# Keeping the index, target, attribute and feature tiles of the first two quads of each conv in SBUF

### Which function is being tuned?

```python
h = silu(edge_features @ W_fc1 / sqrt(NEF))
w = h @ W_fc2 / sqrt(RN)
e0, e1 = h0[edge_src], h1[edge_src]          # gather from the table of the pass before
y0, y1 = edge_attr[:, :1], edge_attr[:, 1:]
m0a = w0 * e0 * y0
m0b = w3 * einsum('eui,ei->eu', e1, y1) / sqrt(3.0)
m1a = (w1 * e0)[:, :, None] * y1[:, None, :]
m1b = w2[:, :, None] * (e1 * y0[:, :, None])
ns = segment_sum(concat([m0a, m0b]), edge_dst)
nv = segment_sum(concat([m1a, m1b]), edge_dst)
# the sums go through W_l2 and are added to the node's own part; then x = layernorm(x + ...)
```

### What does the change do?

Six tiles are added that live for the whole kernel. SyncE fills them at the end of its work in edge layer 0: target rows, from-indices, to-indices and attributes of quads 0 and 1, and their features with 12 and with 16 columns. In each conv, SyncE issues no loads for these two quads, and GpSimd, VectorE and TensorE read the added tiles in the first turn, without a wait on a load. From the second turn on, loads go to the same tiles as before, and the counts that are waited for are lower by those of the two quads.

```diff
--- before.py
+++ after.py
@@ -192,6 +192,7 @@
         msg_ready, msg_copied = sem("msg_ready"), sem("msg_copied")
         hit_done, slot_steps = sem("hit_done"), sem("slot_steps")
         out_ready, out_copied, scattered = sem("out_ready"), sem("out_copied"), sem("scattered")
+        heads_loaded = sem("heads_loaded")
         block = ctx.enter_context(nc.Block(no_gpsimd_drain=True))
 
         def tile(i, k):
@@ -260,6 +261,14 @@
             tile_turns(sp, step)
             sp.dma_start(last_acc[PADDED:ACC_ROWS, :].rearrange("(p r) c -> p (r c)", p=P),
                          w["zeros"][:, 0:2 * last_width]).then_inc(zeroed, 16)
+            for c in range(2):
+                sp.dma_start(w["head_row"][:, c, :], dram["dst_row"][c:c + 1, :].to_broadcast([P, QUAD])).then_inc(heads_loaded, 16)
+                sp.dma_start(w["head_from"][:, c, :], dram["from1"][c * P:(c + 1) * P, :]).then_inc(heads_loaded, 16)
+                sp.dma_start(w["head_to"][:, c, :], dram["to1"][c * P:(c + 1) * P, :]).then_inc(heads_loaded, 16)
+                sp.dma_start(w["head_attr"][:, c, :, :].rearrange("p t k -> p (t k)"), dram["attr4"][c * P:(c + 1) * P, :]).then_inc(heads_loaded, 16)
+            for nf in (12, 16):
+                sp.dma_start(w[f"head_features{nf}"][:, :, :].rearrange("f c e -> f (c e)"), dram[f"features{nf}"][:, 0:2 * QUAD]).then_inc(heads_loaded, 16)
+            sp.wait_ge(heads_loaded, 16 * 10)
             sp.wait_ge(zeroed, 16 * (TURNS + 1))
 
         @block.gpsimd
@@ -582,30 +591,34 @@
             sp.sem_clear(range(min(spent), max(spent) + 1))
 
             def load_from_index(i, c):
-                if isinstance(i, int) and 2 * i + c >= QUADS:
+                if isinstance(i, int) and not 2 <= 2 * i + c < QUADS:
                     return
                 c, i = c % 2, i + c // 2
                 q = 2 * i + c
-                need(sp, index_loaded, 16 * q)
+                need(sp, index_loaded, 16 * (q - 2))
                 sp.nop(nofuse=True)
                 for j in (2 * c, 2 * c + 1):
                     need(sp, gathered[j], 32 * i)
                     sp.nop(nofuse=True)
                 sp.dma_start(from_index[:, c, :], dram["from1"][bass.ds(q * P, P), :]).then_inc(index_loaded, 16)
 
+            def load_quad(i, c):
+                if isinstance(i, int) and i == 0:
+                    return
+                q = 2 * i + c
+                need(sp, pair_done, 2 * q - 2)
+                sp.nop(nofuse=True)
+                need(sp, hid_ready, q - 1)
+                sp.nop(nofuse=True)
+                sp.dma_start(target_row[:, c, :], dram["dst_row"][bass.ds(q, 1), :].to_broadcast([P, QUAD])).then_inc(loaded[c], 16)
+                sp.dma_start(to_index[:, c, :], dram["to1"][bass.ds(q * P, P), :]).then_inc(loaded[c], 16)
+                sp.dma_start(attr[:, c, :, :].rearrange("p t k -> p (t k)"), dram["attr4"][bass.ds(q * P, P), :]).then_inc(loaded[c], 16)
+                sp.dma_start(features[:, c, :], dram[f"features{nf}"][:, bass.ds(q * QUAD, QUAD)]).then_inc(loaded[c], 16)
+
             def turn(i):
                 for c in range(2):
-                    q = 2 * i + c
-                    need(sp, pair_done, 2 * q - 2)
-                    sp.nop(nofuse=True)
-                    need(sp, hid_ready, q - 1)
-                    sp.nop(nofuse=True)
-                    sp.dma_start(target_row[:, c, :], dram["dst_row"][bass.ds(q, 1), :].to_broadcast([P, QUAD])).then_inc(loaded[c], 16)
-                    sp.dma_start(to_index[:, c, :], dram["to1"][bass.ds(q * P, P), :]).then_inc(loaded[c], 16)
-                    sp.dma_start(attr[:, c, :, :].rearrange("p t k -> p (t k)"), dram["attr4"][bass.ds(q * P, P), :]).then_inc(loaded[c], 16)
-                    sp.dma_start(features[:, c, :], dram[f"features{nf}"][:, bass.ds(q * QUAD, QUAD)]).then_inc(loaded[c], 16)
+                    load_quad(i, c)
                     load_from_index(i, c + 1)
-            load_from_index(0, 0)
             turns(sp, turn)
 
         @block.gpsimd
@@ -616,11 +629,12 @@
                 j, i = j % 4, i + j // 4
                 c, r = j // 2, j % 2
                 need(pool, pair_done, 4 * i + j - 3)
-                pool.wait_ge(index_loaded, 16 * (2 * i + c + 1))
+                need(pool, index_loaded, 16 * (2 * i + c - 1))
+                index = w["head_from"] if isinstance(i, int) and i == 0 else from_index
                 for t in range(2):
                     pool.nop(nofuse=True)
                     pool.indirect_dma_start(rows[:, j, t, :], None, table,
-                                            bass.IndirectOffsetOnAxis(ap=from_index[:, c, 2 * r + t:2 * r + t + 1], axis=0)
+                                            bass.IndirectOffsetOnAxis(ap=index[:, c, 2 * r + t:2 * r + t + 1], axis=0)
                                             ).then_inc(gathered[j], 16)
 
             def scatter(i, j):
@@ -694,12 +708,13 @@
                 c, r, s = j // 2, j % 2, j % 2
                 n = 4 * i + j
                 chain.start(n)
-                dve.wait_ge(loaded[c], 64 * (i + 1))
+                head = isinstance(i, int) and i == 0
+                need(dve, loaded[c], 64 * i)
                 need(dve, pair_done, n)
                 need(dve, z_ready, n - 1)
                 need(dve, scattered, 32 * (n - 3))
-                mine = to_index[:, c, 2 * r:2 * r + 2]
-                pair_row = target_row[:, c, 2 * P * r:2 * P * (r + 1)]
+                mine = (w["head_to"] if head else to_index)[:, c, 2 * r:2 * r + 2]
+                pair_row = (w["head_row"] if head else target_row)[:, c, 2 * P * r:2 * P * (r + 1)]
                 nc.vector.tensor_scalar(same_a[:, s, :], pair_row[:, 0:P], mine[:, 0:1], None, ALU.is_equal)
                 nc.vector.tensor_scalar(same_b[:, s, :], pair_row, mine[:, 1:2], None, ALU.is_equal)
                 if find:
@@ -718,7 +733,7 @@
                 else:
                     nc.vector.tensor_copy(slot[:, j, :], w["slots"][:, bass.ds(2 * n, 2)])
                 dve.wait_ge(gathered[j], 32 * (i + 1))
-                y = attr[:, c, 2 * r:2 * r + 2, :]
+                y = (w["head_attr"] if head else attr)[:, c, 2 * r:2 * r + 2, :]
                 e0 = rows[:, j, :, 0:NS]
                 e1 = rows[:, j, :, NS:D].rearrange("p t (k u) -> p t k u", k=3)
                 y1 = y[:, :, 1:4].unsqueeze(3)
@@ -756,8 +771,9 @@
                 c, i = c % 2, i + c // 2
                 q = 2 * i + c
                 need(pe, silu_done, q)
-                pe.wait_ge(loaded[c], 64 * (i + 1))
-                nc.tensor.matmul(p_hid[0:hidden, :], w[pre + "fc1"][:, :], features[:, c, :], start=True, stop=True).then_inc(hid_ready, 1)
+                need(pe, loaded[c], 64 * i)
+                given = w[f"head_features{nf}"] if isinstance(i, int) and i == 0 else features
+                nc.tensor.matmul(p_hid[0:hidden, :], w[pre + "fc1"][:, :], given[:, c, :], start=True, stop=True).then_inc(hid_ready, 1)
 
             def edge_weights(i, j):
                 if isinstance(i, int) and 4 * i + j >= PAIRS:
@@ -1383,7 +1399,9 @@
                                 ("mask", [P, 2, 2 * P], F32), ("spare", [P, 2], I32), ("eps", [P, 1], F32), ("ident4", [P, NV], F32),
                                 ("l0_out_a", [P, D], F32), ("l0_out_b", [P, D], F32),
                                 ("l0_bias", [P, D], F32), ("l0_w2", [P, 2, D], F32),
-                                ("seen", [P, 2 * PAIRS], F32), ("z_target", [P, 2 * PAIRS], F32), ("slots", [P, 2 * PAIRS], I32)):
+                                ("seen", [P, 2 * PAIRS], F32), ("z_target", [P, 2 * PAIRS], F32), ("slots", [P, 2 * PAIRS], I32), ("head_row", [P, 2, QUAD], I32), ("head_from", [P, 2, 4], I32),
+                                ("head_to", [P, 2, 4], I32), ("head_attr", [P, 2, 4, 4], F32),
+                                ("head_features12", [12, 2, QUAD], F32), ("head_features16", [16, 2, QUAD], F32)):
             w[name] = ctx.enter_context(nc.sbuf_tensor("w_" + name, shape, dt))
         prepare(nc, w, dram, bases)
         first_pass(nc, w, dram["x_segments"], bases[0])
```

### What does the profiler show before the change?

How to read it: one execution, slowest core, us unless ns; L and a number is a source line. 1 busy time by engine, 2 the same in 40 slices (tenths; PEclk the granted TensorE clock), 3 DMA queues, 4 the chain that set the end, 5 groups by cost and what they waited for, 6 DMA issues and landing times. The chain is left out here.

```text
span 7451.2 us, 170366 instructions
## 1 busy us (share of the span) xinstructions
PE 6401.4 (86%) x42254; PEld 5370.9 (72%) x42254; DVE 5171.7 (69%) x18665; ACT 3642.2 (49%) x10102; POOL 4710.2 (63%) x3930
## 2 busy tenths in 40 slices
PE   8999999999999888888889888888889888888800
PEld 7788888888888666666678677677678677676700
DVE  4699999999989666666679444444479444444479
ACT  2577777777789222222279322222279322222255
POOL 2466666666622788888822688888822688888811
PEclk9999999999999898898899888999999888889855
DMA  7533333333377444444467444444467444444477
GB/s 258 149 72 74 72 72 74 76 72 74 67 247 257 79 72 73 73 72 72 71 217 262 101 74 75 75 74 76 72 220 262 98 74 74 75 74 76 72 253 271
DMA packets 693126, 866.76 MB, mean 116 GB/s; under 512 B 241147, under 2 KB 481503, under 8 KB 693047
## 3 DMA queue, kind: packets, MB, share of 16 engines
q0 software_dynamic: 363776, 514.66, 34.3%
q1 hardware_dynamic: 328982, 350.86, 16.8%
q10 hardware_dynamic: 288, 0.33, 0.0%
HBM read 446.67 MB, written 418.76 MB: 116 GB/s over the span
## 5 line engine op out<-in xcount | busy, mean ns | idle before, releaser
L780 PE MATMUL c_p_z<-s_c_same_b,s_c_mid 128*128 128x256 f32 x3528 | 1314.9, 460 | 329.3 <-DVE s_c_mid L744 326.9
L633 POOL DMA_INDIRECT base<-s_c_out,s_c_slot x784 | 1287.4, 1642 | 278.4 <-issue 237.1
L661 ACT COPY s_c_zt<-c_p_z 128x768 f32<-128x768 f32 x588 | 469.6, 799 | 2015.4 <-PE c_p_z L781 2015.4
L622 POOL DMA_INDIRECT s_c_rows<-table,s_c_from_index x1176 | 1183.9, 1007 | 373.5 <-issue 355.7
L336 ACT ACTIVATE a_prod<-a_tb,a_attr 128x160 f32<-128x160 f32 x3136 | 935.1, 409 | 185.6 <-PE a_tb L462 183.9
L793 PE MATMUL c_p_out<-w_c_out,s_c_zt 128*128 128x160 f32 (+3 forms) x7056 | 1005.9, 296 | 2.3 <-ACT s_c_out L672 1.7
L780 PEld LDWEIGHTS c_p_z<-s_c_same_b,s_c_mid 128*128 128x128 f32 x3528 | 628.6, 223 | 499.3 <-DVE s_c_mid L744 457.7
L291 POOL DMA_INDIRECT base<-a_out,a_slot x392 | 675.8, 1724 | 476.8 <-ACT a_out L324 377.7
L793 PEld LDWEIGHTS c_p_out<-w_c_out,s_c_zt 128*128 128x128 f32 x7056 | 968.7, 205 | 2.9 <-ACT s_c_out L672 2.0
L781 PEld LDWEIGHTS c_p_z<-s_c_same_a,s_c_mid 128*128 128x128 f32 x3528 | 798.0, 226 | 144.9
L725 DVE TENSOR_TENSOR s_c_dv<-s_c_rows,s_c_attr 128x192 f32<-128x192 f32 x588 | 212.1, 361 | 860.1 <-DMA s_c_rows<-table,s_c_from_index 854.0
(11 more groups left out here) (152 smaller groups left out, 15569.6 us busy)
## 6 DMA issues: line engine op xcount, KB each, us to landing
s_n_src<-base SPq DMA_DIRECT2D x392, 320.0 KB, 3.0
base<-s_n_bout POOLq DMA_DIRECT2D x294, 320.0 KB, 2.5
table<-s_n_tout POOLq DMA_DIRECT2D x294, 320.0 KB, 3.0
s_c_target_row<-dst_row SPq DMA_DIRECT2D x294, 256.0 KB, 3.0
acc<-w_zeros SPq DMA_DIRECT2D x49, 648.0 KB
s_n_agg<-acc SPq DMA_DIRECT2D x98, 324.0 KB, 3.6
f_src<-x_segments SPq DMA_DIRECT2D x98, 320.0 KB, 4.1
base<-f_bout POOLq DMA_DIRECT2D x98, 320.0 KB, 3.9
```

The costliest lines, as they stand in the source:

```text
L622: pool.indirect_dma_start(rows[:, j, t, :], None, table, bass.IndirectOffsetOnAxis(ap=from_index[:, c, 2 * r + t:2 * r + t + 1], axis=0)). ...
L633: pool.indirect_dma_start(acc, bass.IndirectOffsetOnAxis(ap=slot[:, j % 4, t:t + 1], axis=0), out[:, j % 2, t, :], None, compute_op=ALU.ad ...
L661: nc.scalar.copy(zt[:, j % 2, :, :].rearrange("p k e -> p (k e)"), p_z[j % 2][:, 0:6 * P]).then_inc(z_copied, 1)
L780: nc.tensor.matmul(z, mid[:, s, 1, k, :], same_b[:, s, :], start=True, stop=False)
```

### How fast was the old version?

| | |
|---|---|
| median of 3 runs | 7449.4 us (7447.79 to 7456.48) |
| profiled execution, own time | 7452.97 us |
| its span | 7451.2 us |
| mean granted TensorE clock | 0.916 |
| busy PE / DVE / POOL / ACT | 6401.4 / 5171.7 / 4710.2 / 3642.2 us |

### Did it help?

Change in run time: -0.23%.

| | before | with the change |
|---|---|---|
| median of 17 runs each | 7448.41 us | 7431.56 us (7426.87 to 7435.74) |
| ratio | | 0.9977 (0.9971 to 0.9984) |
| span of the profiled execution | 7451.2 us | 7431.7 us |

The kernel is 0.23% faster, 16.9 us by the medians. That is past the lower end of the range (7433). It is clear that it became faster; whether by more than 0.2% the interval leaves open. In time the interval says 12 to 22 us. One of the 17 runs before took 7713.5 us, in a slower state of the chip; the ratio leaves it out, and without it the median before is 7448.3 us.

A forecast was written before the change was run, and what follows sets the result against it. The prediction took each conv's start to be bound by its first loads, then a steady 6.6 us per pair; 3 x (3.2 to 4.0) = 9.6 to 12 us saved, forecast 7439.5 us, range 7433 to 7447.

The forecast's parts named there:

- the head start: Start of each conv: 3.2 to 4.0 us sooner, kept through the steady pace, 9.6 to 12 us over three convs.
- The loads of the first turn stand on the path: Conv start behind the barrier: nothing computes while the first pair waits for index and feature loads.
- The first gather starts 2.4 us sooner: GpSimd in the first conv: with indices resident, the first gather starts near 2435.3 instead of 2437.65.
- The first edge-weight product on VectorE gains 3.2 us: Conv start, where gathers and matmul meet: the product comes near 2440.4 instead of 2443.66.
- given back at the second pair: Second pair of each conv: gathers of 1.02 us and more set the start, leaving 2.4 us per conv, 7442 us.
- a slightly longer period of the ring of buffers: Steady part of the convs: 0.04 us more on each of 588 pairs outweighs the gain, about 7463 us.
- the full sum: Three conv starts together: 3 x (3.2 to 4.0) = 9.6 to 12 us, or 0.13 to 0.16%.
- The fill costs nothing: Tail of edge layer 0: ten added loads behind SyncE's last zero store at 2003.23 should cost nothing.
- Nothing outside the starts changes: Rest of the kernel: no gain counted; the convs' steady pace, 6.6 us per pair, is not touched.

### Why the forecast had the direction and the place, but too small a size

The main cause of the measured gain is the start of each conv. From the last store of the node pass to `base`, the nodes' own part, to TensorE's first message sum it was 15.7, 16.0 and 15.9 us and became 11.7 us in each: 12.7 us of the measured 16.9. Each start came back in a second trace to 0.1 us, and with the six tiles filled but unread the starts stayed at 15.8 to 16.1 us. Two steps of the forecast failed: it sized the head start too small (9.9 us where 12.7 were measured), and it put everything outside the starts at nothing, where some 4 us are.

- *The loads of the first turn stand on the path, since nothing else runs.* Right. Before, the hidden layer's matmul began 8.1 to 8.4 us after the last `base` store, released by the features load; now 4.0 us, released by the start of the block.
- *The first gather starts 2.4 us sooner.* Too high. Against the last store of the table it came 1.8 us sooner (from 5.9 to 4.1 us), because GpSimd began 0.66 us later than TensorE (2432.67 against 2432.01). The forecast took SyncE's first issue as the moment at which all engines start.
- *The first edge-weight product on VectorE gains 3.2 us.* Nearly right: 11.9 us after the last store of the table before, 8.4 after, 3.45 sooner.
- *The conv's head start is between 3.2 (what VectorE's product gains) and 4.0 us, 9.6 to 12 us in all; the number forecast takes 9.9.* This term was undersized. TensorE's first sum came 4.1 to 4.4 us sooner, 12.7 us in all. What sets it is TensorE's own queue (hidden layer, edge weights, second hidden layer, second edge weights), which moved by all of the 4.1 to 4.4 us that the features' wait had cost: from the hidden layer's matmul to the first sum it is 7.6 to 7.7 us in every start before and after. With the change the first message was done at 2439.02 (2438.81 plus 0.21) and the sum began only at 2439.66, when the second edge weights were through; before, at 2445.69 and 2446.94. VectorE's product is not on that path as long as the gathers come early too. Two kernels with one part of the change each show this: with only the features resident the starts gained 1.2, 2.7 and 2.9 us, and TensorE waited 1.59 us for a message whose rows came late; with only the from-indices resident they gained 0.4 to 0.7 us, and VectorE waited 1.73 us for the edge weights. Each part alone runs into the other's wait, so the whole (12.7 us) is more than the sum of the two (8.2).
- *Some of it may be given back at the second pair, 7442 us, or a slightly longer period of the ring of buffers may give back more, 7463 us.* Neither happened. From first sum to last scatter the three convs took 3847.9 us before and 3848.3 after. The gathers named as the threat take less than was read from the first one (1.02 us and more): over the first conv before they took 0.94 to 1.22 us, with a median of 0.98. The number forecast, 7439.5, lay near halfway between the case of 7442 and the full sum; it should have stood at the full sum or a little past it.
- *The fill costs nothing.* Right: the ten loads were issued by 2006 us, 41 us ahead of the next stage, and the kernel with filled and unread tiles was not slower (ratio 0.9997, 0.9988 to 1.0006).
- *Nothing outside the starts changes.* The forecast had no term for it. This step failed as far as the runs show, and with it the range: the 12.7 us of the starts alone would have given 7435.7 us, inside the range forecast, 7433 to 7447. The other 4.2 us of the 16.9 are not at the starts (another 1.0 us of the distance to the forecast is its base, 7449.4 from three runs, where 17 gave 7448.4). They are not firm: the interval of the measured gain, 12 to 22 us, still holds the 12.7, and a repeat of both kernels gave 15.6 us by the medians. With the tiles allocated or filled and no other change, three comparisons gave medians 2.5, 3.8 and 5.0 us lower, each with an interval that holds no difference. The fill is not needed for it: in the trace of the changed kernel 3.55 us had been gained before the first added load was issued. In the last pass 1.5 us or more are gone in both traces of the changed kernel and in none of the others. The cause is open: moved tiles, and the place of the program's instructions, were not separated further.

The Trainium skill, "DMA: Bandwidth & Descriptors", section "Anatomy of one DMA — SWDGE (gpsimd) path", puts the fixed cost of a DMA that GpSimd issues at about 2.0 us, most of it the receipt of the write. The small loads here are issued by SyncE, and the trace of the kernel before has nearly the same for them: from the end of the issue of the first index load (2435.27 plus 0.33) to the gather it released (2437.65) there are 2.05 us. How much of it is the receipt no run here shows.

### To carry to other kernels

Where a stage starts cold behind a barrier, its small first loads can cost their full latency plus their place in the issue order (here 4 us from the first issue to the data of the fifth load), and data that is the same in every stage can be fetched once under an earlier one. Follow both chains from the barrier to the first instruction that joins them, and count a chain's whole head start when the other comes early enough; here one chain's wait taken out alone gained 6.8 us or 1.4 us, both together 12.7 us. For gains of a few tenths of a per cent, leave room in the range for some us from parts that were not touched.

### What was not expected of the hardware?

The last pass has the same instructions in all kernels, but not the same pace. Its stores of the result, from the view of one line, in the kernel with filled unread tiles, then in the two traces of the changed kernel:

```profile
L1264 POOL DMA_DIRECT2D result<-s_n_xn x98: 542/542/628, 7115.2 to 7446.1; - x98
```

```profile
L1271 POOL DMA_DIRECT2D result<-s_n_xn x98: 539/542/628, 7099.4 to 7428.8; - x98
```

```profile
L1271 POOL DMA_DIRECT2D result<-s_n_xn x98: 539/539/626, 7100.5 to 7429.9; - x98
```

From the first store to the last it is 330.9 us in the one and 329.4 in both of the other, with the tiles at the same places; the five other traces, of the kernel before and of those with other parts of the change, have 330.9 to 331.2 us. The difference grows evenly over the pass, which speaks for the program and not the moment as its source; what in the program makes it was not tried.

TensorE's clock also came back sooner behind the first start, but this cannot be put down to the change. The stretches of the kernel before and then of the changed one (us; busy us of PE, PEld, DVE, ACT, POOL with counts; granted clock; DMA share; GB/s):

```profile
2447.00:2451.00 4.00, 4.00 (x14) 3.46 (x13) 3.09 (x15) 0.00 (x0) 0.73 (x1) 0.50 0.18 42
2451.00:2455.00 4.00, 4.00 (x26) 3.85 (x26) 3.77 (x18) 1.60 (x2) 0.00 (x0) 0.91 0.27 75
```

```profile
2436.00:2440.00 4.00, 4.00 (x9) 2.19 (x8) 3.24 (x14) 0.60 (x1) 3.08 (x4) 0.50 0.22 59
2440.00:2444.00 4.00, 3.87 (x19) 3.21 (x18) 3.86 (x19) 0.80 (x1) 2.33 (x3) 0.84 0.28 68
```

Before, the clock was still at half (1.2 GHz) in the stretch that ends 11.7 us after the first matmul (2439.26), in which TensorE was busy throughout; with the change it was at 0.84, a mean of half and full (2.4 GHz), in the stretch that begins 8.0 us after it (2432.01). In this conv the first scatter came 1.2 us sooner against the first sum, in the second trace of the change 1.1 us; in the other two convs it did not. In the second start of the changed kernel (first matmul at 4125.10) the granted clock was still 0.50 up to 4137.1, 12.0 us behind it. And with only the from-indices resident, whose first matmul starts nearly as late as before, it was already 0.78 in the microsecond from 2448.03, 9.0 us behind the first matmul (2439.03), and the first scatter came 1.5 us sooner. So the return of the clock varies by 3 us and more from start to start, within one kernel too; what decides it is not shown.
